# Counting pairs of nodes: the one-hot tile of the source rows made on GpSimd beside VectorE's tile of the columns

## The diff under test

The 128-column comparison goes from VectorE's step to a step of GpSimd, which has its own semaphore `spread_src`. GpSimd's 784 comparisons are written out with constant addresses, with no loop; TensorE waits for both semaphores. Shapes, types and the buffers stay.

```diff
+    spread_src = sem("spread_src")
     spread, counted, kept_u, added_u = sem("spread"), sem("counted"), sem("kept_u"), sem("added_u")
...
                 prior(v, counted, u, 2)
                 for j in range(UT):
                     c = bass.ds(u.n * UT + j, 1)
-                    v.tensor_scalar(is_src[u.slot(2)][:, j, :], icols[:, 0:P], srcp[:, c], None, ALU.is_equal)
                     ins = v.tensor_scalar(is_col[u.slot(2)][:, j, :], icols, cidx[:, c], None, ALU.is_equal)
                 ins.then_inc(spread, 1)
...
+        @block.gpsimd
+        def _(pool):
+            def step(u):
+                prior(pool, counted, u, 2)
+                for j in range(UT):
+                    ins = pool.tensor_scalar(is_src[u.slot(2)][:, j, :], icols[:, 0:P], srcp[:, u.n * UT + j:u.n * UT + j + 1], None,
+                                             ALU.is_equal)
+                ins.then_inc(spread_src, 1)
+            for n in range(NU):
+                step(Group(n // TURN, n % TURN))
+
         @block.tensor
         def _(pe):
             def step(u):
                 pe.wait_ge(spread, done(u))
+                pe.wait_ge(spread_src, done(u))
                 prior(pe, kept_u, u, 4)
```

## What the kernel has to compute

```python
def _gin_conv(h, src, dst, W, b, num_nodes):
    agg = jax.ops.segment_sum(h[src], dst, num_segments=num_nodes)
    return jax.nn.relu((h + agg) @ W + b)
...
def _aggregate(x, src, dst, num_nodes):
    return jax.ops.segment_sum(x[src], dst, num_segments=num_nodes)
...
edge_index = jnp.stack([src, dst])          # dst is sorted
x = _layernorm(x + _L0_gnn_ref(x, edge_index, ...))   # two times _gin_conv
x = _layernorm(x + _L1_gnn_ref(x, edge_index))        # two times _aggregate
x = _layernorm(x + _L2_gnn_ref(x, edge_attr_64, edge_attr_2, edge_index, ...))
x = _layernorm(x + _L3_gnn_ref(x, edge_index, edge_type_4, 3125, ...))
```

## Baseline

| | |
|---|---|
| Time, median of 3 runs | 3445.11 us (3437.52 to 3446.3) |
| The profiled execution | 3449.1 us, its span 3447.4 us |
| VectorE busy over the span | 1907.8 us (55%) |
| GpSimd busy over the span | 1570.9 us (46%) |
| First and last source comparison start (L1116) | 126.4 us and 477.3 us |
| From 200 to 300 us, in the counting: VectorE, ScalarE, TensorE, GpSimd busy | 100.00, 73.24, 59.14, 0.00 us |

### One profiled run, no edit

One profiled execution on the slowest core, in us unless ns is written; L12 is line 12 of the kernel. 1 busy time (PEld: TensorE's weight loads), 2 busy tenths in 40 slices (PEclk: granted clock), 3 DMA queues, 4 the chain that ended last, 5 costly groups with the idle time before them and its releaser, 6 DMA issues. The chain is left out here.

```text
span 3447.4 us, 51644 instructions
## 1 busy us (share of the span) xinstructions
PE 2049.3 (59%) x13221; PEld 1611.9 (47%) x13317; DVE 1907.8 (55%) x4690; ACT 1328.4 (39%) x3481; POOL 1570.9 (46%) x1581
## 2 busy tenths in 40 slices
PE   1355546647634388888787878743555555555543
PEld 1122225545522266766665656743444444444443
DVE  5999985454553145444444444244555555555554
ACT  0377768749821256666666666100000000000000
POOL 0200000000000477777777777006777777777760
PEclk9999989879965589888999999555555555555555
DMA  1000000000000455555555555102222222222220
GB/s 40 7 0 0 0 0 0 0 0 0 0 14 0 127 143 145 142 141 141 143 141 145 141 145 139 38 19 76 67 68 67 67 66 66 66 67 66 65 57 11
DMA packets 136985, 225.93 MB, mean 66 GB/s; under 512 B 65303, under 2 KB 97740, under 8 KB 136406
## 3 DMA queue, kind: packets, MB, share of 16 engines
q0 software_dynamic: 62720, 180.33, 19.8%
q1 hardware_dynamic: 74185, 44.73, 4.5%
HBM read 215.47 MB, written 9.43 MB: 65 GB/s over the span
## 5 line engine op out<-in xcount | busy, mean ns | idle before, releaser
L2174 POOL DMA_INDIRECT mem<-rows_d,src_i x784 | 767.5, 979 | 391.2 <-issue 237.2
L2174 POOL DMA_INDIRECT mem<-kv_d,src_i x784 | 774.3, 988 | 291.8 <-issue 291.8
L2062 POOL MEMSET mem<- 128x6290 f32 x1 | 5.3, 5342 | 893.3 <-POOLq L919 893.3
L1285 ACT ACTIVATE mem<-mem 125x625 bf16 (+1 forms) x300 | 368.1, 1327 | 54.6 <-PEq L1222 54.6
L2430 ACT ACTIVATE mem<-mem 128x64 f32<-128x64 f32 x1568 | 383.8, 337 | 0.0
L2696 ACT ACTIVATE mem<-mem 128x32 f32<-128x32 f32 x98 | 22.5, 229 | 929.5 <-DVE mem L2623 929.5
L2412 ACT ACTIVATE mem<-bank,ab 128x512 f32<-128x512 f32 x294 | 201.6, 686 | 444.7 <-PE bank L2359 252.0
L1278 PE MATMUL bank<-mem 125*125 125x192 bf16 x2500 | 275.3, 257 | 161.7 <-ACT mem L1285 161.3
L2686 PE MATMUL bank<-ident,mem 8*128 8x8 f32 x784 | 183.3, 359 | 305.7 <-DVE mem L2613 305.7
L1130 PE MATMUL bank<-mem 128*125 128x500 bf16 x784 | 208.5, 389 | 214.0 <-DVE mem L1117 213.2
L2686 PEld LDWEIGHTS bank<-ident,mem 8*128 8x128 f32 x784 | 174.0, 322 | 332.1 <-DVE mem L2613 332.1
(11 more groups left out here) (275 smaller groups left out, 3861.7 us busy)
## 6 DMA issues: line engine op xcount, KB each, us to landing
mem<-rel_d SPq DMA_DIRECT2D x392, 64.0 KB, 2.5
mem<-rows_d,src_i POOLq DMA_INDIRECT x784
mem<-kv_d,src_i POOLq DMA_INDIRECT x784, 2.5
mem<-split_d SPq DMA_DIRECT2D x392, 7.5 KB
rows_d<-mem SPq DMA_DIRECT2D x1, 3918.5 KB
mem<-flag_d SPq DMA_DIRECT2D x196, 8.0 KB
split_d<-mem SPq DMA_DIRECT2D x2, 1171.9 KB
mem<-rows_d SPq DMA_DIRECT2D x1, 1562.5 KB
```

Source lines behind the costliest of these rows:

```text
L1285: chunks(act, lambda c: widen(act, c, for_act, lambda to, a: act.activation(to, a, ACT.Relu), act_wide))
L2174: pool.indirect_dma_start(self.rows[u][:, j, 0:self.width], None, self.tab, bass.IndirectOffsetOnAxis(ap=src_i[:, c:c + 1], axis=0)).then_ ...
```

## A guess before measuring

VectorE was taken to bind at 1.79 us a unit; with turns, 1.15 + 1.14 = 2.29 us, up to 2.65 us, taken as 2.5 us: 0.71 us more in 196 units, about +140 us, 3585 us, range 3370 to 3740.

## Timing with the edit

Slower: a run takes 4.0% more time than it did.

The changed kernel takes 3582.45 us (median of 4 runs, 3576.62 to 3584.27) where the kernel before takes 3444.71 us (median of 4 runs). The ratio is 1.0401, with a 95% interval of 1.0382 to 1.042: 4% slower. The profiled span is 3580.3 us.

The account below looks back on a forecast made before the run.

Parts of the forecast that it names:

- VectorE bound the stage at 1.79 us a unit: Counting stage, 196 units of four comparison pairs: VectorE's comparisons run back to back, four pairs taking 1.68 us of 1.79 us.
- ScalarE had slack: Counting stage: ScalarE waits 91 us, 0.47 us a unit, so it needs 1.32 us.
- A GpSimd comparison costs about 285 ns: Moved source comparison on GpSimd: priced from a selection over the same 128x128 shape; four make 1.14 us a unit.
- 500 ns as a worse case: Source comparison on GpSimd: at 500 ns with turns, 3.15 us a unit, about 3710 us.
- The engines take turns: Counting stage: GpSimd runs only between VectorE's comparisons, so work adds to 2.29 us, or 2.65 us without VectorE's overlap.
- 1.15 and 1.14 us: Per counting unit: VectorE's work left after moving four source comparisons, and GpSimd's four comparisons at 285 ns.
- 2.5 us a unit, +140 us, 3585 us: Counting stage: 0.71 us more in each of 196 units; slower was given chance 0.68.
- The other side: Counting stage: engines overlap freely at 285 ns, ScalarE binds at 1.32 us, 92 us go, 3353 us; chance of faster 0.27.

## Afterwards

### Why the prediction was right in its number and wrong in its mechanism

The main cause is GpSimd's own price for a comparison of 128 columns. It takes 0.578 us from start to start when VectorE's 500-column comparisons are left out, where the same comparison cost VectorE 0.16 us; four make 2.31 us a unit against the 1.79 us that VectorE needed for the whole unit before. With those left out the kernel still took 3547.1 us, 102.9 of the 138 us lost. The other 35 us are the slowdown where both engines compare: beside VectorE a GpSimd comparison takes 0.628 us.

- **VectorE bound the stage at 1.79 us a unit, and ScalarE had slack:** right as to who waits for whom. With the source comparisons left out altogether the kernel ran 48 us faster, and in the changed kernel VectorE's idle time before the column comparison went from 0.0 to 183.5 us.
- **A GpSimd comparison costs about 285 ns, as a selection over the same shape does:** this step failed. Almost alone it takes 594 ns in the median. With 64 columns instead of 128 the shortest took 432 instead of 593 ns, so a column costs 2.5 ns, and about 270 ns are fixed. The selection has the right shape but was another operation on another type (float32), and its 285 ns were taken for the price of the comparison. The forecast named 500 ns as a worse case; the truth lay beyond it.
- **The engines take turns, so 1.15 and 1.14 us add to 2.3 to 2.65 us:** this step failed too. In the trace VectorE's four comparisons lie inside the 2.60 us of GpSimd's four, VectorE idles 183.5 us and GpSimd, once started, never. Strict turns at the measured price would give 1.15 + 2.31 = 3.46 us a unit; it took 2.51 us. With two of the four source comparisons back on VectorE, turns would have given 2.63 us; it took 1.72 us, and the kernel ran at 3431.18 us, faster than before.
- **2.5 us a unit, +140 us, 3585 us:** measured 2.51 us and 3582.45 us. The sum came out because a price half as large as the true one was added to work that in truth runs alongside: 4 x 0.628 = 2.51 us is GpSimd by itself. The match of the number is luck: two errors cancelled, and the same reasoning would have called the split of two and two a loss.
- **The other side, free overlap with ScalarE binding at 1.32 us and 92 us gained:** its floor was mis-sized. With the source comparisons left out altogether the kernel took 3396.19 us, a gain of 48 us. Behind the 0.47 us that ScalarE waited for TensorE lay a second wait: in 147 of the 196 units it still waited 0.24 us for its own last instruction, which no faster neighbour removes. The range of the forecast began at 3370 us, above the 3353 us of this other side, so it did not cover its own strongest rival.

The Trainium skill, "SBUF — State Buffer", section "Who interferes with whom", has a VectorE tensor_scalar in a 2-port mode and a GpSimd instruction exclude each other for a whole instruction. The trace agrees only in part: both become longer where they meet (GpSimd 594 to 644 ns in the median, VectorE's column comparison 351 to 403 ns in the mean), but they do not exclude each other for a whole instruction, since 2.51 us a unit is far below the 3.46 us of turns. In which mode VectorE's comparison runs, no run shows.

### What to carry to other kernels

Before work is moved to an idle engine, price it there by the same operation, shape and type; a neighbouring operation's row is only a guess, and here it was half the truth. Then ask what the receiving engine's whole share takes against the period it must keep: four comparisons at 0.58 us could not fit into 1.79 us, while two could, and that split was 0.4% faster than the kernel before. A wait in front of an engine is slack only as far as no other wait lies behind it: of ScalarE's 0.47 us about half stayed, as a wait for its own last instruction.

### What the runs showed of the hardware

- GpSimd's comparison of an int16 row with a scalar of each partition, 128 columns to bf16, costs 0.578 us from start to start almost alone. By the shortest records (593 and 432 ns) 64 columns fewer cost 161 ns less, 2.5 ns a column. VectorE's slope for the same work is (0.26 - 0.16) us / 372 = 0.27 ns a column. The Trainium skill, "GPSIMD Engine Reference", section "4.1 Engine selection", calls one-input work on GpSimd roughly line-rate, in its row on elementwise add, multiply and max. For this comparison a column cost nine times VectorE's, and the measurement decides.
- Overlap slowed both engines. GpSimd's mean went from 596 ns almost alone to 646 ns beside the column comparisons, and to 734 ns when VectorE was busy without a gap. VectorE's column comparison had a mean of 347 ns with GpSimd idle after the first two units, 379 ns with two comparisons of GpSimd a unit and 403 ns with GpSimd busy throughout. Which part of an instruction the other waits for was not tried.
- TensorE's granted clock in the stage fell from 1.00 to 0.57 when its products went from 224 to 160 in 100 us, at no cost here, since GpSimd waited for none of them.
